# Routing logits as eight more columns of the attention's output product

## The chip, the cores and the metric

The kernel runs on one NeuronCore of one Trainium2 chip. The metric is the device time of one execution in microseconds (us). In the texts below PE is TensorE (its weight loads are listed apart as PEld), DVE is VectorE, ACT is ScalarE, POOL is GpSimd and SP is the engine whose queue issues most transfers. L357 and the like are lines of the kernel.

## The reference, cut to what matters

A cross-attention layer with a tanh gate is followed by a mixture of experts in which each expert chooses its tokens. There are 32 batches of 112 rows of 256 numbers, with 375 context rows of 128 numbers each, 16 heads of 16, and 8 experts.

```
q, k, v = layernorm(x) @ Wq + bq, ctx @ Wk + bk, ctx @ Wv + bv
out = softmax(q k^T / sqrt(16)) v                     # per batch and head
x1  = x + tanh(g_xattn) * (out @ Wo + bo)
xt  = layernorm(x1)                                   # rows of 256 numbers
S   = sigmoid(xt @ Wg).T                              # 8 experts x 3584 tokens
G, I = top_k(S, 896)                                  # per expert
result = x1 + tanh(g_ffn) * scatter_add(experts(xt[I]) * G)
```

The routing logits are xt @ Wg, eight numbers for each row.

## The kernel before

The program has three stages, one after the other: attention, routing, and the experts. The change is in the attention stage, which takes the first 521 us of the span. The order on each engine is written out by hand: each engine has its own program text, and semaphores join them.

**Query steps.** The loop over j = 0 to 7 prepares the queries. Each step takes a group of four batches: statistics and normalisation of x, eight transposes on PE (x_transposes) into two banks pT, two copies to xnT (x_copies, on DVE for the first six groups), and the query product q_product for two halves t. Queries and keys are kept as sums of three bfloat16 parts; q_rest and the later calls of keys subtract the part already taken from what stands in the accumulator, and q_low and k_third on DVE cut off the last part. Four batches get their keys in this loop, and from j = 5 the first score maxima are taken there.

**Main loop.** After it, a step m of the main loop works on several batches at once, in twelve sub-steps u. PE computes transposed scores for batch m+1 (scores_t), which ACT turns into exponentials, and plain scores for the later half of batch m+2's heads and the earlier half of batch m+3's (scores_s, two banks pS in turn), of which DVE takes the maximum (score_max). It also makes the products with the values (weighted), the transposes of batch m's output at u = 2 (L835) and u = 6 (L864), the output product at u = 9 (L891), the keys of batch m+5 (keys, in the bank pK, with DVE's k_third in between), and the values of batch m+2. DVE adds the bias (added), gates and adds x (gated), and runs the second layernorm as eleven small links (layernorm), spread over this step and the next, which end in x2 (L490). SP stores x1 and x2.

**The logits.** In step m, PE transposes x2 of batch m-1 at u = 7 (L877), and ACT copies it to x2T. A step later, at u = 2, PE multiplies it by wg (L828), and ACT copies the eight numbers per row to T.lg. The bank pM[0] is shared by the pieces that A_PIECES lists, in that order, and bank_free makes PE wait for the reader of the piece before:

```
A_PIECES = [(2, lg_copied, -2, 1, 1), (3, v_copied, 2, 2, 1), (6, cct_copied, 0, 1, 1), (7, xt_copied, -1, 1, 1),
            (9, wo_read, 0, 1, 1)]
```

The loop runs from m = FIRST = -1 to m = 33, its last step being there for the last logits alone.

Of the kernel before, what the change touches and what calls it, by code (L numbers as in the profile page):

```python
# [17 lines left out]
TOK = B * LQ  # L18
CAP = TOK * 2 // NE
# [39 lines left out]
def attention(nc, T, w, x, ctx_in, x1_out, xn_out):  # L59


    with ExitStack() as ctx:  # L62
# [5 lines left out]
        def banks(name, n=2):  # L68
# [6 lines left out]
        wo, wg = sb("wo", [128, 2, D]), sb("wg", [128, 2, NE])  # L75
        bq_raw, bq, bk, bo = sb("bq_raw", [128, 2]), sb("bq", [128, 2]), sb("bk", [128, 2]), sb("bo", [LQ, D])
# [23 lines left out]
        xb = [sb(f"xb{i}", [LQ, D]) for i in range(2)]  # L100
        x1 = [sb(f"x1_{i}", [LQ, D]) for i in range(2)]
        x2 = [sb(f"x2_{i}", [LQ, D]) for i in range(2)]
        x2T = sb("x2T", [128, 2 * LQ])
# [32 lines left out]
        xt_ready, xt_copied, lg_ready, lg_copied = sem("xt_ready"), sem("xt_copied"), sem("lg_ready"), sem("lg_copied")  # L136

        FIRST, LAST, G = -1, B + 2, B // 4
# [6 lines left out]
        A_PIECES = [(2, lg_copied, -2, 1, 1), (3, v_copied, 2, 2, 1), (6, cct_copied, 0, 1, 1), (7, xt_copied, -1, 1, 1),  # L145
                    (9, wo_read, 0, 1, 1)]
# [14 lines left out]
        def k_bank(b, t):  # L161
            return pS[0] if b < EARLY_K and t == 1 else pK

# [19 lines left out]
        def _(sp):  # L183
# [31 lines left out]
            sp.dma_start(wq_raw[:], w.Wq.rearrange("(k p) n -> p k n", p=128)).then_inc(wq_loaded, 16)  # L215
            x_group(1)
# [3 lines left out]
            sp.dma_start(wo[:], w.Wo.rearrange("(k p) n -> p k n", p=128)).then_inc(wo_loaded, 16)  # L220
# [3 lines left out]
            sp.dma_start(wg[:], w.Wg.rearrange("(k p) n -> p k n", p=128)).then_inc(wg_loaded, 16)  # L224
# [15 lines left out]
            for m in range(FIRST, LAST):  # L240
# [7 lines left out]
                if live(m + 1):  # L248
                    b = m + 1
                    wait(sp, x1_ready, b - 1)  # L250
                    sp.dma_start(xb[b % 2][:], x[b * LQ:(b + 1) * LQ]).then_inc(xb_loaded[b % 2], 16)
                if live(m - 1):
# [3 lines left out]
                    sp.dma_start(x1_out[rows], x1[b % 2][:]).then_inc(stored[b % 2], 16)  # L256
# [7 lines left out]
        def _(act):  # L264
# [15 lines left out]
            act.dma_start(bo[:], w.bo.partition_broadcast(LQ)).then_inc(bias_loaded, 16)  # L280
# [8 lines left out]
            def k_part(b, t, part):  # L289
                act.wait_ge(k_ready[t], 3 * b + part + 1)  # L290
                if t == 0 and part == 0:
                    wait(act, kst_loaded[(b - 2) % 4], 96 * ((b - 2) // 4 + 1))
                    if b == 0:
                        act.wait_ge(bias_loaded, 5 * 16)
# [56 lines left out]
            for m in range(FIRST, LAST):  # L351
                for u in range(12):
# [7 lines left out]
                    if u == 1 and live(m - 2):  # L360
                        act.wait_ge(lg_ready, m - 1)
                        act.activation(T.lg[:, (m - 2) * NE:(m - 1) * NE], pM[0][0:LQ, 0:NE], ACT.Copy).then_inc(lg_copied, 1)
# [13 lines left out]
                    if u == 7 and live(m - 1):  # L376
                        act.wait_ge(xt_ready, m)
                        act.activation(x2T[:], pM[0][:, 0:2 * LQ], ACT.Copy).then_inc(xt_copied, 1)
# [10 lines left out]
        def _(dve):  # L389
            XS = 12  # L390
# [12 lines left out]
            def x_scale(g):  # L403
# [10 lines left out]
                if g > 0:  # L414
                    dve.sem_inc(rs_ready, 1)

# [39 lines left out]
            def added(b):  # L456
                xo, p = x1[b % 2], b % 2
                if b == 0:
                    dve.wait_ge(gx_ready, 1)
                    dve.wait_ge(bo_done, 1)  # L460
                wait(dve, stored[p], 32 * (b // 2))
                dve.wait_ge(wo_ready, b + 1)
                dve.tensor_tensor(xo[:], pM[0][0:LQ, 0:D], bo[:], ALU.add).then_inc(wo_read, 1)

            def gated(b):
                xo, p = x1[b % 2], b % 2
                dve.wait_ge(wo_read, b + 1)
                dve.wait_ge(xb_loaded[p], 16 * (b // 2 + 1))
                dve.scalar_tensor_tensor(xo[:], xo[:], gx[0:LQ], xb[p][:], ALU.mult, ALU.add).then_inc(x1_ready, 1)

            def x1_statistics(b):
                dve.wait_ge(x1_ready, b + 1)
                dve.bn_stats(stats[:], x1[b % 2][:]).then_inc(ln, 1)

            def layernorm(b, k):
# [9 lines left out]
                elif k == 2:  # L485
                    ins = dve.tensor_scalar(yb, nvh[:].bitcast(I32), 0x7FFFFFFF, 1, ALU.bitwise_and, ALU.logical_shift_right)
# [1246 lines left out]
```

## Time and profile before

| | us |
|---|---|
| three runs | 918.26, 921.96, 922.36 |
| their median | 921.96 |
| span of the profiled execution | 920.0 |
| PE busy in it | 842.9 |
| DVE busy in it | 700.1 |
| ACT busy in it | 576.5 |

The profile gives the span of its own execution, from the first to the last instruction, and no device time beside it; the median of the runs is 1.96 us above that span. Busy times overlap: the engines work side by side, and a large share says that an engine has little idle time, not that each of its instructions is waited for.

### The profile page before, as it was taken

The numbers are of one execution on the slowest core, as the hardware profiler recorded it, in microseconds if no ns is written. First come the engines' busy times: TensorE is split into PE (matmuls) and PEld (weight loads), VectorE is DVE, ScalarE is ACT, GpSimd is POOL, SyncE is SP. The second block draws the span as 40 slices with busy tenths as digits, with TensorE's granted clock in tenths as the row PEclk, the third lists the DMA queues.
The fourth block names the chain that finished last, engine by engine and source line by source line (L and its number), as shares of the span: only waits on it lengthen the run. The fifth ranks groups of instructions, "written<-read, shape, count | busy, mean of one in ns | idle before, by whom it ended". The sixth has DMA issues, their size and how long they took to land. (4 is left out here: it accounts for less than half of the span.)

```text
span 920.0 us, 22337 instructions
## 1 busy us (share of the span) xinstructions
PE 842.9 (92%) x8392; PEld 674.8 (73%) x8392; DVE 700.1 (76%) x1900; ACT 576.5 (63%) x1251; POOL 233.9 (25%) x212
## 2 busy tenths in 40 slices
PE   5989999999999999999999404999999999999995
PEld 3545778778777777777777202888888989898885
DVE  6887898898898888888885685787576767674542
ACT  2656776776776776776766112848494756658471
POOL 4750000000000000000000242076465656654404
PEclk9999999999999999999999655999999999999998
DMA  8835675675675576575531301343526253544303
GB/s 189 202 75 116 138 170 141 145 172 134 151 171 145 140 173 146 138 174 146 120 83 33 114 1 29 115 127 91 128 50 138 48 129 57 138 96 105 35 7 41
DMA packets 96212, 104.64 MB, mean 114 GB/s; under 512 B 11745, under 2 KB 92273, under 8 KB 96113
## 3 DMA queue, kind: packets, MB, share of 16 engines
q1 hardware_dynamic: 84128, 88.50, 38.5%
q0 software_dynamic: 10752, 14.69, 9.5%
q8 instruction: 64, 1.05, 0.5%
q10 hardware_dynamic: 1232, 0.12, 0.1%
q14 instruction: 36, 0.29, 0.1%
HBM read 39.60 MB, written 14.68 MB: 59 GB/s over the span
## 5 line engine op out<-in xcount | busy, mean ns | idle before, releaser
L429 DVE TENSOR_REDUCE a_nm<-a_pS 112x1 f32<-112x375 f32 x512 | 265.4, 542 | 50.4 <-PE a_pS L690 46.9
L287 ACT ACTIVATE a_P<-a_pT 128x448 f32<-128x448 f32 x258 | 139.3, 548 | 61.7 <-PE a_pT L684 60.4
L690 PE MATMUL a_pS<-a_kst,a_qst 96*112 96x375 bf16 x512 | 154.4, 331 | 3.3 <-DVE a_nm L429 2.4
L1640 PE MATMUL e_p<-w2hl,e_hh 128*128 128x512 f32 x440 | 156.9, 397 | 0.0
L684 PEld LDWEIGHTS a_pT<-a_qst,a_kst 98*128 98x128 bf16 x1536 | 110.5, 99 | 41.0 <-issue 10.9
L684 PE MATMUL a_pT<-a_qst,a_kst 98*128 98x112 bf16 x1536 | 133.7, 213 | 2.2 <-ACT a_P L287 1.3
L1642 PE MATMUL e_p<-w2hl,e_hl 128*128 128x256 f32 x440 | 122.9, 279 | 0.0
L1434 POOL DMA_INDIRECT out_dram<-e_y,e_idx x56 | 89.3, 1595 | 110.6 <-ACT e_y L1473 104.6
L1146 POOL MEMSET r_factors<- 128x1 f32 x12 | 0.5, 103 | 458.0 <-POOLq L62 457.8
L1520 DVE TENSOR_TENSOR e_hl<-e_hid,e_hh 128x384 fp32r<-128x384 f32 (+1 forms) x128 | 77.9, 624 | 47.2 <-ACT e_hh L1466 46.3
L1640 PEld LDWEIGHTS e_p<-w2hl,e_hh 128*128 128x128 f32 x440 | 82.5, 187 | 18.6
L1623 PE MATMUL e_p<-e_exh,w1h 128*128 128x512 f32 (+1 forms) x256 | 94.1, 368 | 0.3 <-DVE e_exl L1511 0.3
L1623 PE MATMUL e_p<-e_exh,w1l 128*128 128x512 f32 (+1 forms) x256 | 93.8, 366 | 0.0
L1623 PE MATMUL e_p<-e_exl,w1h 128*128 128x512 f32 (+1 forms) x256 | 93.7, 366 | 0.0
L1473 ACT ACTIVATE e_y<-e_y,e_gate 128x256 f32<-128x256 f32 x55 | 28.0, 509 | 95.2 <-DVE e_y L1541 95.2
L1465 ACT ACTIVATE e_hid<-e_p,e_b1e 128x384 f32<-128x384 f32 (+1 forms) x128 | 81.8, 639 | 8.1 <-PE e_p L1623 1.7
L287 ACT ACTIVATE a_room<-a_pT 128x448 f32<-128x448 f32 x126 | 68.8, 548 | 28.7 <-PE a_pT L684 28.1
L295 ACT ACTIVATE a_kp<-a_pK,a_bk 128x375 bf16<-128x375 f32 x120 | 69.9, 582 | 25.6 <-PE a_pK L722 16.3
L1642 PEld LDWEIGHTS e_p<-w2hl,e_hl 128*128 128x128 f32 x440 | 82.6, 188 | 0.0
L1466 ACT ACTIVATE e_hh<-e_p,e_b1e 128x384 fp32r<-128x384 f32 (+1 forms) x128 | 80.9, 632 | 0.0
L690 PEld LDWEIGHTS a_pS<-a_kst,a_qst 96*112 96x112 bf16 x512 | 59.0, 129 | 26.8 <-DVE a_nm L429 19.4
L1412 POOL DMA_INDIRECT e_ex<-xn_scratch,e_idx x49 | 71.6, 1461 | 17.6 <-issue 12.8
(237 smaller groups left out, 1554.2 us busy)
## 6 DMA issues: line engine op xcount, KB each, us to landing
a_kst<-a_kp SPq DMA_DIRECT2D x192, 192.0 KB, 3.5
w<-in_L_ffn_W_dram SPq DMA_DIRECT2D x16, 1024.0 KB, 7.1
a_qst<-a_qp SPq DMA_DIRECT2D x96, 112.0 KB, 3.6
a_craw<-in_ctx_dram SPq DMA_DIRECT2D x32, 128.0 KB
a_room<-in_x_dram SPq DMA_DIRECT2D x8, 448.0 KB, 6.2
a_xb<-in_x_dram SPq DMA_DIRECT2D x32, 112.0 KB, 2.9
out_dram<-a_x SPq DMA_DIRECT2D x32, 112.0 KB, 1.9
xn_scratch<-a_x SPq DMA_DIRECT2D x32, 112.0 KB, 2.1
```

What stands on the lines that cost most here:

```text
L287: act.activation(P[(4 * b + quad) % 3][:, c, :], pT[u % 2][:, 0:4 * LQ], ACT.Exp).then_inc(exp_done, 1)
L429: dve.tensor_reduce(nm[:, h:h + 1], pS[h % 2][0:LQ, 0:LK], AXX, ALU.max, negate=True).then_inc(s_used, 1)
L684: last = pe.matmul(pT[u % 2][:, j * LQ:(j + 1) * LQ], kst[b % 4][:, h, c * 128:(c + 1) * 128], q_of(b, slice(None), h), start=True, stop=True)
L690: pe.matmul(pS[h % 2][0:LQ, 0:LK], q_of(b, slice(0, ROWS), h), kst[b % 4][0:ROWS, h, 0:LK], start=True, stop=True).then_inc(s_ready, 1)
L1412: pool.indirect_dma_start(out=ex[:, g, :], out_offset=None, in_=xn, in_offset=bass.IndirectOffsetOnAxis(ap=rows[:, g:g + 1], axis=0))\
L1434: pool.indirect_dma_start(out=out, out_offset=bass.IndirectOffsetOnAxis(ap=idx[r % 2][:, g:g + 1], axis=0), in_=y[g][:], in_offset=None, c ...
L1465: act.activation(hid[k % 4][:, 0:n], p1[k % 3][:, 0:n], ACT.Gelu, bias=b1e[:, f:f + 1])
L1466: act.activation(hh[:, f, g0 * 128:g1 * 128], p1[k % 3][:, 0:n], ACT.Gelu, bias=b1e[:, f:f + 1])\
L1520: dve.tensor_tensor(hl[:, f, cols], hid[k % 4][:, 0:n], hh[:, f, cols].bitcast(F32), ALU.subtract).then_inc(hl_done, 1)
L1623: last = pe.matmul(p1[(8 * c + f) % 3][:, 0:n], w[:, k, fs], v[:, k, cols], start=(j == 0), stop=(j == 5))
L1640: pe.matmul(p2[g % 2][:], hh[:, f, rows], T.w2hl[r % 2][:, f].rearrange("p q d -> p (q d)"), start=(f == 0), stop=(f == 7), skip_group_che ...
L1642: last = pe.matmul(p2[g % 2][:, 0:D], hl[:, f, rows], T.w2h[r % 2][:, f, :], start=False, stop=(f == 7), skip_group_check=True)
```

## The change

The layernorm ahead of the logits is taken out of the product. With r the reciprocal standard deviation of a row of x1, the logits are r * (x1 - mean(x1)) @ Wg, and taking the mean off x1 is the same as taking the mean off the columns of Wg (wgc). Since x1 = x + g * (out @ Wo + bo), the product x1 @ wgc is a share of x plus g * out @ (Wo wgc), plus the bias's share. So wo, bo, xb and x1 become 264 columns wide (DX):

- The eight new columns of wo are computed once, in the step m = FIRST: the columns' mean by a product with a matrix of 1/256, four transposes of wo, a product with wgc, and the same for the bias.
- The share of x comes from the query steps: xnT, the transposed normalised x, is multiplied by wg (x_logits, eight matmuls per step); DVE multiplies the result by the standard deviation (sdx, xg).
- The output product, added and gated treat the eight columns with the other 256.
- POOL copies the share of x into xb (x_part), and multiplies the eight columns of x1 by r into T.lg (logits).
- L877, L828, the two copies on ACT and the last step of the loop go.

```diff
-        wo, wg = sb("wo", [128, 2, D]), sb("wg", [128, 2, NE])
+        wo, wg = sb("wo", [128, 2, DX]), sb("wg", [128, 2, NE])
...
-        FIRST, LAST, G = -1, B + 2, B // 4
+        FIRST, LAST, G = -1, B + 1, B // 4
...
-        A_PIECES = [(2, lg_copied, -2, 1, 1), (3, v_copied, 2, 2, 1), (6, cct_copied, 0, 1, 1), (7, xt_copied, -1, 1, 1),
-                    (9, wo_read, 0, 1, 1)]
+        A_PIECES = [(3, v_copied, 2, 2, 1), (6, cct_copied, 0, 1, 1), (9, wo_read, 0, 1, 1)]
...
+            sp.dma_start(wg[:], w.Wg.rearrange("(k p) n -> p k n", p=128)).then_inc(wg_loaded, 16)
             x_group(1)
...
+            act.dma_start(bo_raw[:], w.bo.rearrange("(k p) -> p k", p=128),
+                          allow_slow_non_contiguous=True).then_inc(bias_loaded, 16)
...
+            def x_part(b):
+                pool.wait_ge(xg_read, b // 4 + 1)
+                wait(pool, x1_ready, b - 1)
+                pool.tensor_copy(xb[b % 2][:, D:DX], xg[:, b, :]).then_inc(xe_set, 1)
+
+            def logits(b):
+                pool.wait_ge(ln, 11 * b + 11)
+                pool.tensor_scalar(T.lg[:, b * NE:(b + 1) * NE], x1[b % 2][:, D:DX], y[:], None, ALU.mult).then_inc(lg_done, 1)
...
+            def x_logits(g):
...
+                wait(pe, xg_read, g)
+                for b in range(4):
+                    for k in range(2):
+                        last = pe.matmul(x_bank(g)[0:LQ, b * NE:(b + 1) * NE], xnT[:, k, b * LQ:(b + 1) * LQ], wg[:, k, :],
+                                         start=(k == 0), stop=(k == 1))
+                last.then_inc(xg_ready, 1)
...
                 q_product(j, 1)
+                x_logits(j)
                 early_s(2, 3)
                 q_rest(j, 1, 0)
...
-                    if u == 2 and live(m - 2):
-                        bank_free(m, A_PIECES, 2)
-                        pe.wait_ge(xt_copied, m - 1)
...
-                        for k in range(2):
-                            last = pe.matmul(pM[0][0:LQ, 0:NE], x2T[:, k * LQ:(k + 1) * LQ], wg[:, k, :], start=(k == 0),
-                                             stop=(k == 1))
-                        last.then_inc(lg_ready, 1)
...
+                    if u == 5 and m == FIRST:
+                        pe.wait_ge(v_copied, 3)
+                        pe.wait_ge(mean_set, 1)
+                        for k in range(2):
+                            last = pe.matmul(pM[0][:, 0:NE], mean_of[:], wg[:, k, :], start=(k == 0), stop=(k == 1))
+                        last.then_inc(wg_mean, 1)
...
-                    if u == 7 and live(m - 1):
-                        bank_free(m, A_PIECES, 7)
-                        pe.wait_ge(x2_ready, m)
+                    if u == 7 and m == FIRST:
+                        pe.wait_ge(wgc_ready, 1)
                         for k in range(2):
-                            last = pe.transpose(pM[0][:, k * LQ:(k + 1) * LQ], x2[(m - 1) % 2][:, k * 128:(k + 1) * 128],
-                                                T.ident[0:LQ, 0:LQ])
-                        last.then_inc(xt_ready, 1)
+                            for r in range(2):
+                                last = pe.transpose(pM[0][:, r * D + k * 128:r * D + (k + 1) * 128],
+                                                    wo[:, k, r * 128:(r + 1) * 128], T.ident[:])
+                        last.then_inc(wot_ready, 1)
...
-                            last = pe.matmul(pM[0][0:LQ, 0:D], ccT[:, k * LQ:(k + 1) * LQ], wo[:, k, :], start=(k == 0),
+                            last = pe.matmul(pM[0][0:LQ, 0:DX], ccT[:, k * LQ:(k + 1) * LQ], wo[:, k, :], start=(k == 0),
...
+                    if u == 9 and m == FIRST:
+                        pe.wait_ge(wot_copied, 1)
+                        for k in range(2):
+                            for r in range(2):
+                                last = pe.matmul(pM[0][:, k * NE:(k + 1) * NE], woT[:, r, k * 128:(k + 1) * 128], wgc[:, r, :],
+                                                 start=(r == 0), stop=(r == 1))
+                        last.then_inc(wog_ready, 1)
...
+                    if u == 11 and m == FIRST:
+                        pe.wait_ge(bv_ready, 2)
+                        pe.wait_ge(wog_copied, 1)
+                        for j, (lhs, rhs) in enumerate([(bv_wide[:, k, :], wo[:, k, D:DX]) for k in range(2)] +
+                                                       [(bo_wide[:, k, :], wgc[:, k, :]) for k in range(2)]):
+                            last = pe.matmul(pM[0][0:LQ, 0:NE], lhs, rhs, start=(j == 0), stop=(j == 3))
+                        last.then_inc(bog_ready, 1)
```

The order of PE's instructions in the second query step (j = 1) of the kernel before. A row names line, operation, output, the two operands and the output's shape; a_room holds the normalised x, a_qp the query parts, a_cT the transposed context:

```order
L657 MATMUL a_pO<-a_xnT,a_wq 128x448 x2
L720 MATMUL a_pK<-a_cT,a_wk 128x375
L657 MATMUL a_pM<-a_xnT,a_wq 128x448 x2
L662 MATMUL a_pO<-a_qp,a_negb 128x448
L722 MATMUL a_pK<-a_kp,a_negb 128x375
L720 MATMUL a_pS<-a_cT,a_wk 128x375
L649 MATMUL a_pT<-ident,a_room 128x112 x8
```

The same step on PE in the changed kernel:

```order
L704 MATMUL a_pO<-a_xnT,a_wq 128x448 x2
L781 MATMUL a_pK<-a_cT,a_wk 128x375
L704 MATMUL a_pM<-a_xnT,a_wq 128x448 x2
L715 MATMUL a_pS<-a_wg,a_xnT 112x8 x8
L721 MATMUL a_pO<-a_qp,a_negb 128x448
L783 MATMUL a_pK<-a_kp,a_negb 128x375
L781 MATMUL a_pS<-a_cT,a_wk 128x375
L696 MATMUL a_pT<-ident,a_room 128x112 x8
```

Eight matmuls stand anew between the second query product and the next group's transposes, and everything behind them on PE comes after them.

A steady step on PE in the kernel before, from u = 2 to the second keys product, and from the first values product at u = 7 to the output product at u = 9. The maxima's scores are L690, the transposed scores L684:

```order
L690 MATMUL a_pS<-a_kst,a_qst 112x375 x2
L828 MATMUL a_pM<-a_wg,a_x2T 112x8 x2
L835 MATMUL a_pM<-ident,a_O 112x128 x4
...
L701 MATMUL a_pO<-a_P,a_V 32x112 x12
L877 MATMUL a_pM<-ident,a_x_0 128x112 x2
L684 MATMUL a_pT<-a_qst,a_kst 128x112 x4
L733 MATMUL a_pM<-identb,a_mm 32x112
L690 MATMUL a_pS<-a_kst,a_qst 112x375
L684 MATMUL a_pT<-a_qst,a_kst 128x112 x4
L690 MATMUL a_pS<-a_kst,a_qst 112x375
L891 MATMUL a_pM<-a_wo,a_ccT 112x256 x2
```

The same places on PE in the changed kernel:

```order
L749 MATMUL a_pS<-a_kst,a_qst 112x375 x2
L889 MATMUL a_pM<-ident,a_O 112x128 x4
...
L760 MATMUL a_pO<-a_P,a_V 32x112 x12
L743 MATMUL a_pT<-a_qst,a_kst 128x112 x4
L794 MATMUL a_pM<-identb,a_mm 32x112
L749 MATMUL a_pS<-a_kst,a_qst 112x375
L743 MATMUL a_pT<-a_qst,a_kst 128x112 x4
L749 MATMUL a_pS<-a_kst,a_qst 112x375
L953 MATMUL a_pM<-a_wo,a_ccT 112x264 x2
```

L828 and L877 are gone, and the output product is eight columns wider; the rest stands as it stood.

POOL in the changed kernel, behind its last memset, with the semaphores that each instruction waits for:

```order
L671 COPY a_xb<-a_xg 112x8 [waits a_xg_read]
L675 TENSOR_SCALAR lg<-a_x_0,a_y 112x8 [waits a_ln]
L671 COPY a_xb<-a_xg 112x8 [waits a_x1_ready,a_xg_read]
L675 TENSOR_SCALAR lg<-a_x_1,a_y 112x8 [waits a_ln]
```

Before, POOL had no instruction in the main loop; now it has these two for each batch.

## Rows read from the trace of the kernel before

**Rows 1.** The page, busy us of each engine, its share of the span, instructions.

```profile
PE 842.9 (92%) x8392; PEld 674.8 (73%) x8392; DVE 700.1 (76%) x1900; ACT 576.5 (63%) x1251; POOL 233.9 (25%) x212
```

**Rows 2.** Windows: us; busy PE, PEld, DVE, ACT, POOL; PEclk; DMA share; GB/s.

```profile
27.23:34.47 7.24, 7.00 (x29) 3.79 (x29) 6.16 (x21) 4.94 (x11) 3.63 (x4) 1.00 0.80 204
75.80:89.00 13.20, 12.43 (x178) 8.80 (x177) 9.84 (x21) 9.33 (x21) 0.00 (x0) 1.00 0.40 82
300.00:313.76 13.76, 13.76 (x193) 10.80 (x192) 12.08 (x38) 10.12 (x25) 0.00 (x0) 1.00 0.60 153
```

**Rows 3.** Timeline of a steady step: start, duration, engine, line, records, [idle before <- releaser].

```profile
103.23 0.54 ACT L357 ACTIVATE a_O<-a_pO 128x448 f32<-128x448 f32 x1
...
305.25 0.32 PE L690 MATMUL a_pS<-a_kst,a_qst 96*112 96x375 bf16 x1
305.61 0.55 DVE L429 TENSOR_REDUCE a_nm<-a_pS 112x1 f32<-112x375 f32 x1 [0.38 <-PE a_pS L690]
...
312.40 0.60 DVE L453 SCALAR_TENSOR_TENSOR a_kp<-a_pK,a_bk,a_kp 128x375 bf16<-128x375 f32 x1
313.05 0.30 PEld L720 LDWEIGHTS a_pK<-a_cT,a_wk 128*128 128x128 f32 x2 [0.39 <-DVE a_kp L453]
...
319.01 0.32 PE L690 MATMUL a_pS<-a_kst,a_qst 96*112 96x375 bf16 x1
319.37 0.55 DVE L429 TENSOR_REDUCE a_nm<-a_pS 112x1 f32<-112x375 f32 x1 [0.38 <-PE a_pS L690]
...
460.96 0.54 ACT L357 ACTIVATE a_O<-a_pO 128x448 f32<-128x448 f32 x1
```

**Rows 4.** Timeline of the same step: the two removed pieces on PE.

```profile
310.40 0.47 PE L828 MATMUL a_pM<-a_wg,a_x2T 128*112 128x8 f32 x4
310.52 0.34 PE L828 MATMUL a_pM<-a_wg,a_x2T 128*112 128x8 f32 x2
310.72 0.63 PE L835 MATMUL a_pM<-ident,a_O 128*112 128x128 f32 x4
...
316.89 0.41 PE L877 MATMUL a_pM<-ident,a_x 112*128 112x112 f32 x2
317.13 0.36 PE L684 MATMUL a_pT<-a_qst,a_kst 98*128 98x112 bf16 x4
```

**Rows 5.** Timeline of a query step, PE and DVE.

```profile
29.61 1.67 PE L657 MATMUL a_pM<-a_xnT,a_wq 128*128 128x448 f32 x4
31.11 0.35 PE L662 MATMUL a_pO<-a_qp,a_negb 128*128 128x448 bf16 x1
32.09 0.93 PE L649 MATMUL a_pT<-ident,a_room 112*128 112x112 f32 x8
32.67 1.16 DVE L176 COPY a_xnT<-a_pT 128x448 f32<-128x448 f32 x2 [0.91 <-PE a_pT L649]
34.48 0.30 PEld L657 LDWEIGHTS a_pO<-a_xnT,a_wq 128*128 128x128 f32 x2 [0.41 <-DVE a_qp L423]
```

**Rows 6.** Timeline: DVE beside POOL, and DVE ahead of a score in a steady step.

```profile
30.64 0.41 DVE L418 TENSOR_SCALAR a_room<-a_room,a_xmv,a_xrs 112x256 f32<-112x256 f32 x1
...
60.77 2.65 POOL L616 MEMSET a_kst<- 2x3072 int32 x1
62.12 1.46 DVE L418 TENSOR_SCALAR a_room<-a_room,a_xmv,a_xrs 112x256 f32<-112x256 f32 x1
...
314.94 0.17 DVE L436 TENSOR_TENSOR a_mm<-a_nm,a_mm 112x16 bf16<-112x16 f32 x1
...
315.92 0.33 PE L690 MATMUL a_pS<-a_kst,a_qst 96*112 96x375 bf16 x1
```

**Rows 7.** Timeline near the end of the attention stage.

```profile
511.15 0.51 PE L877 MATMUL a_pM<-ident,a_x 112*128 112x112 f32 x2 [0.45 <-ACT a_ccT L371]
512.10 1.62 PE L891 MATMUL a_pM<-a_wo,a_ccT 128*112 128x256 f32 x3 [0.45 <-ACT a_x2T L378]
...
518.63 0.43 SPq L257 DMA_DIRECT2D xn_scratch<-a_x  x1
```

More of the change, by code:

```diff
@@ L18 @@
 TOK = B * LQ
+DX = D + NE
+G_X = B // 4
 CAP = TOK * 2 // NE
@@ L99, in attention @@
         ccT = sb("ccT", [128, 2 * LQ])
-        xb = [sb(f"xb{i}", [LQ, D]) for i in range(2)]
-        x1 = [sb(f"x1_{i}", [LQ, D]) for i in range(2)]
+        xb = [sb(f"xb{i}", [LQ, DX]) for i in range(2)]
+        x1 = [sb(f"x1_{i}", [LQ, DX]) for i in range(2)]
         x2 = [sb(f"x2_{i}", [LQ, D]) for i in range(2)]
-        x2T = sb("x2T", [128, 2 * LQ])
         stats, mv = sb("stats", [LQ, 6]), sb("mv", [LQ, 2])
@@ L162, in k_bank, with x_bank @@
             return pS[0] if b < EARLY_K and t == 1 else pK
+        def x_bank(g):
+            return pS[1] if g <= EARLY_K else pK
         def by_pair(q):
@@ L255, in _ @@
                     rows = slice(b * LQ, (b + 1) * LQ)
-                    sp.dma_start(x1_out[rows], x1[b % 2][:]).then_inc(stored[b % 2], 16)
+                    sp.dma_start(x1_out[rows], x1[b % 2][:, 0:D]).then_inc(stored[b % 2], 16)
                     sp.dma_start(xn_out[rows], x2[b % 2][:]).then_inc(stored[b % 2], 16)
@@ L375, in _ @@
                         k_part(m + 5, 1, 1)
-                    if u == 7 and live(m - 1):
-                        act.wait_ge(xt_ready, m)
-                        act.activation(x2T[:], pM[0][:, 0:2 * LQ], ACT.Copy).then_inc(xt_copied, 1)
+                    if u == 8 and m == FIRST:
+                        act.wait_ge(wot_ready, 1)
+                        act.activation(woT[:].rearrange("p k n -> p (k n)"), pM[0][:], ACT.Copy).then_inc(wot_copied, 1)
                     if u == 9 and live(m + 2):
@@ L485, in layernorm @@
                 elif k == 2:
+                    wait(dve, lg_done, b)
                     ins = dve.tensor_scalar(yb, nvh[:].bitcast(I32), 0x7FFFFFFF, 1, ALU.bitwise_and, ALU.logical_shift_right)
@@ L576, in _ @@
                 links(m - 1, 10, 11)
+                if m == FIRST:
+                    dve.wait_ge(wg_mean, 1)
+                    dve.tensor_tensor(wgc[:], wg[:], pM[0][:, 0:NE].unsqueeze(1).to_broadcast([128, 2, NE]), ALU.subtract)\
+                       .then_inc(wgc_ready, 1)
                 if m == B:
@@ L627, in _ @@
                 pool.memset(kp[i][:, :, :, LK:KPAD], 0.0).then_inc(pads_set, 1)
+            pool.memset(mean_of[:], 1.0 / D).then_inc(mean_set, 1)
             for g in range(1, G):
@@ L635, in _ @@
                     pool.memset(V[g - 1][:, :, :, DK:DK + 1], 1.0).then_inc(v_set, 1)
+            def x_part(b):
[5 more added lines that the diff above has]
+                pool.tensor_scalar(T.lg[:, b * NE:(b + 1) * NE], x1[b % 2][:, D:DX], y[:], None, ALU.mult).then_inc(lg_done, 1)
+            x_part(0)
+            x_part(1)
+            for b in range(B):
+                logits(b)
+                if live(b + 2):
+                    x_part(b + 2)
         @block.tensor
@@ L798, in _ @@
                     for k in range(2):
-                        last = pe.matmul(pK[0:LQ, 0:D], bv_wide[:, k, :], wo[:, k, :], start=(k == 0), stop=(k == 1))
+                        last = pe.matmul(pK[0:LQ, 0:D], bv_wide[:, k, :], wo[:, k, 0:D], start=(k == 0), stop=(k == 1))
                     last.then_inc(bo_ready, 1)
```

64 lines of the change are left out of this document (44 added, 20 removed).

## The prediction

> **What bounds the kernel now.** I read the busy times first [rows 1]: TensorE (PE) is busy for 92% of the span and VectorE (DVE) for 76%. Those are averages over the stages. So I read three stretches in which the change acts [rows 2]: a query step (27.23 to 34.47), the first step of the main loop (75.80 to 89.00) and a steady step (300.00 to 313.76). The last shows PE busy for all of its 13.76 us and DVE for 12.08. Taken alone this says that any work taken from PE shortens the step. The timeline says something narrower.
>
> In the timeline of one steady step [rows 3] DVE begins head 5's maximum at 305.61 and runs on without a wait to L453, at 312.40. PE, which started that head at 305.25, works beside it, reaches L720 too early, and waits 0.39 us for L453. From L720 at 313.05 PE then runs without a wait to the next head 5, at 319.01, and DVE's next maximum of that head starts at 319.37. So a step is a stretch that DVE sets (305.61 to 313.05 with the hand-over, 7.44 us), one that PE sets (313.05 to 319.01, 5.96 us) and a hand-over of 0.36: 13.76. The copies of L357 at 103.23 and at 460.96 are 26 steps apart: 357.73 / 26 = 13.76 us, the same.
>
> In a query step [rows 5] the two engines take turns: the transposes L649 follow PE's other work, the copies L176 wait 0.91 us for them, and the next step's L657 waits for DVE after that. No wait there names a transfer.
>
> **Removed from a batch.** Two pieces of PE work go: two transposes (L877) and two logits matmuls (L828). L877 stands in the stretch that PE sets: 316.89 to the next start at 317.13 [rows 4], 0.24 us, and that comes off the step. L828 stands in the other one: 310.40 to 310.72, 0.32 us, in front of the 0.39 us wait for L453. Taken away, it makes that wait 0.71 us and nothing shorter. ScalarE's two copies were on neither stretch. Added in the same step: eight columns on 256 in the output product and on two DVE operations. A DVE operation of 256 columns took 0.41 us [rows 6], so eight more are 0.013 each; for the product I take as much twice, since it is two matmuls. Net per steady step: 0.24 less some 0.05, -0.20 us (bounds -0.15 and -0.25: PE may find the next exponential a little late, or the added columns may cost nothing). Over 26 steps: **-5.2**.
>
> The last steps of the loop have no new keys, so no L453 in the middle, and there both pieces may count: each gives between 0.20 and 0.24 + 0.32 - 0.05 = 0.51. I take 0.37 for four of them, 1.5 us. In the very last one the output product at 512.10 waited for the copy behind L877 at 511.15 [rows 7]; it starts 0.95 us sooner. Together **-2.4** (bounds -1.5 and -3.2). The attention stage closes on the store of x2, whose issue on the SP queue takes 0.43 us [rows 7], and not on the last logits, so the logits' dropping out at the end gives nothing more. All that the change can win is then 7.6 us.
>
> **Added in the query steps.** Each gets eight matmuls with eight columns of output and a 128 x 112 stationary operand, between L657 and L662. A float32 matmul leaves two records, so 16 per step. L828 has the same shape with the same operands' sizes: its four records took 0.32 us, the last two 0.20 (310.52 to 310.72) [rows 4]; the eight transposes L649, a record each, are shown with 0.93 us, the tail of the last included [rows 5], so under 0.12 each. I take 0.08 to 0.10 a record, 1.28 to 1.60 a step. Between these, 1.45, since in a run of them no other work stands between the loads of weights. They stand ahead of L649 on PE, the copies wait for L649, and so the whole step moves: 8 x 1.45 = **+11.6** (bounds +10.2 and +12.8). DVE's two small operations per step (four numbers a row; 32 numbers a row) go where it waits 0.91 us already, and that wait becomes longer, so I cost them at nothing; if the cover were gone they would be two operations of at most 0.17 us each (L436's size [rows 6]), 0.3 us a step.
>
> The Trainium skill, "TensorE: Matmul & The Clock Gate", section "Back-to-back issue gap", gives about 60 cycles, some 25 ns at full clock, between matmuls of up to 64 columns when taken alone. By that the 16 would take 0.4 us a step and 3.2 us in all, and with the sum below the change would come to -2.1 us, a time of 920. The rows of L828 speak against it here, with four times as much for one record.
>
> **Added in the first step of the main loop.** The mean of the gate's weights (two matmuls, 4 records), four transposes of the output weights, then 8 and 8 records for the eight new columns and for their bias: 24 instructions of the kinds above at 0.08 to 0.10, about 2.2 us. PE is busy for 12.43 of the 13.20 us in that step [rows 2], so at most 0.77 could fall into gaps; against that stand four hand-overs to DVE and ScalarE and back, each of the size of the 0.36 us above. I take **+2.3** (bounds +1.5 and +3.3). At the start one more transfer is issued ahead of the second group of x, and one on ScalarE's queue: at 0.43 us an issue [rows 7], between nothing and +0.5; I take nothing, as x_group(1) is used a step later.
>
> **Added beside the steps.** GpSimd (POOL), idle in the main loop, gets a copy and a multiplication of 112 x 8 for each batch, and two waits are added: DVE's gating waits for the copy, made a step earlier, and its third layernorm link waits for the multiplication of the batch before. Behind both stand the maxima on which PE waits, but both are due several microseconds before. Nothing.
>
> **The sum.** +11.6 + 2.3 - 5.2 - 2.4 = +6.3 us. The profiled execution has a span of 920.0 and the page gives no more of it; the median of the runs, 921.96, is 1.96 above. 920.0 + 6.3 + 1.96 = 928.3; I say **928**. With all bounds one way: +10.2 + 1.5 - 6.5 - 3.2 = +2.0, or 924; the other way +12.8 + 3.3 + 0.5 - 3.9 - 1.5 = +11.2, or 933.
>
> **Rivals.**
> PE is the bound everywhere. Then both pieces come back in every step: 30 x 0.51 + 0.95 = 16.3 us, net -2.4, and the time is 919.6: no change, with the gain and the cost nearly equal. For it speaks PE's 13.76 of 13.76; against it the 0.39 us that L720 waits, and DVE's 7 us without a pause ahead of it. It decides as soon as DVE's stretch is shorter than PE's work beside it, that is if DVE had 0.4 us less to do there. 0.12.
>
> The query steps hide the new matmuls. If transfers or DVE set their length, the 11.6 falls away and the time is 921.96 + 2.3 - 7.6 = 916.7: faster. For it: the DMA engines are at 0.80 and DVE at 6.16 of 7.24 [rows 2]. Against it: DVE's 0.91 us wait is for PE, and PE is busy for 7.00. It needs PE to wait for over 1 us in a step now, and it is idle for 0.24. 0.08.
>
> POOL's two operations hold up DVE. A DVE operation that takes 0.41 us (L418 at 30.64) took 1.46 at 62.12, beside a POOL memset that ran from 60.77 to 63.42, and ended only with it [rows 6]. The multiplication becomes due as the last small link ends, just as L436 (314.94) is to run; behind that stand two maxima, and PE's L690 at 315.92, without slack. If each batch loses L436's own 0.17 us there, it is 30 x 0.17 = 5.1 us more, and the time is 933.4. Against it: the POOL operations are short (8 of 256 columns), and this stretch of DVE has room of 13.76 - 12.08 = 1.68 us. The Trainium skill, "SBUF — State Buffer", on the two sides of SBUF, says that DVE and GpSimd share one pair of ports, held for a whole instruction by the one that comes first; the row at 62.12 agrees. 0.13.
>
> **Chances.** My own case, 924 to 933 around 928, has 0.60; I put three fifths of it above 926.6. The 0.07 that the named cases leave is for what I don't see, 0.05 of it slower and 0.02 faster. One half per cent (4.6 us) is about what a measurement of this kernel can tell from no change. Faster by more, below 917.4: the hidden matmuls, 0.08 + 0.02 = 0.10. Within: the first rival and two fifths of my own case, 0.12 + 0.24 = 0.36. Slower: the rest of it and POOL's, 0.36 + 0.13 + 0.05 = 0.54. The range is 920 to 934: it takes in my own bounds, POOL's 933.4 and most of the first rival.
>
> **What would show it.** In the profile after: eight matmuls in each query step taking 1.3 to 1.6 us, and a query step of 8.7 us in place of 7.24; steady steps of 13.56; L720's wait at about 0.7 us in place of 0.39; a first step some 2 us longer; and the attention stage ending some 6 us later. The prediction is wrong if the steady step is 13.3 or less (PE was the bound), if the query steps stay near 7.3, or if the steady step has not become shorter although L877 is gone, with a wait of DVE or PE behind POOL in its place.

## The result, and the profile after

The changed kernel takes 929.36 us (median of 4 runs, 928.15 to 930.6), the kernel before 920.11 (4 runs, 917.55 to 922.36). The ratio is 1.0101, with a 95% interval of 1.0079 to 1.0122: about 1% slower, as forecast (928, range 920 to 934). The profiled execution has a span of 928.6 us against 920.0. The forecast stood on 921.96, the median of the first three runs of the kernel before; on 920.11 the same +6.3 would have made 926.4. The change itself, +9.25 us by the medians and +8.6 by the spans, is larger than the forecast's +6.3.

The table takes both traces apart at the same events: the first query product, the first transposed scores, and the copies of O on ScalarE, of which there are 32. The last column is the term of the prediction's sum.

| stretch | before | after | difference | forecast |
|---|---|---|---|---|
| start, to the first query product | 11.94 | 12.11 | +0.17 | 0 |
| query steps, to the first transposed scores | 63.86 | 76.09 | +12.23 | +11.6 |
| first step, to the first copy of O | 14.01 | 19.02 | +5.01 | +2.3 |
| 26 steps, to the 27th copy of O | 357.43 | 352.54 | -4.89 | -5.2 |
| last steps, to the start of routing | 73.95 | 69.84 | -4.11 | -2.4 |
| routing and experts | 398.8 | 399.0 | +0.2 | 0 |
| span | 920.0 | 928.6 | +8.6 | +6.3 |

Here are the windows of the changed kernel that answer to [rows 2]: a query step, the last query step, the first step up to the first copy of O, and a steady step (us; busy PE, PEld, DVE, ACT, POOL; PEclk; DMA share; GB/s):

```profile
30.40:39.14 8.74, 8.51 (x45) 5.40 (x45) 6.55 (x23) 5.08 (x11) 3.98 (x4) 1.00 0.87 202
78.54:88.20 9.66, 9.26 (x39) 4.63 (x40) 6.78 (x16) 2.67 (x5) 0.00 (x0) 0.85 0.56 125
88.20:107.22 19.02, 18.41 (x207) 14.08 (x206) 10.90 (x26) 10.30 (x23) 0.00 (x0) 0.80 0.26 59
300.00:313.56 13.56, 13.40 (x187) 10.15 (x187) 12.13 (x37) 9.82 (x25) 0.44 (x2) 1.00 0.65 154
```

The query step is 1.5 us longer, with PE busy 1.51 us more. The first step stands out in a column other than the busy times: PEclk is 0.80 (and 0.85 in the last query step), that is, part of it ran at the lower of the clock's two levels (1.2 GHz in place of 2.4). It was 1.00 before [rows 2].

The timeline of a query step shows where the matmuls went and who waits, as in [rows 5], with DVE's two new operations (L424 and L429):

```profile
32.77 1.67 PE L704 MATMUL a_pM<-a_xnT,a_wq 128*128 128x448 f32 x4
34.28 1.65 PE L715 MATMUL a_pS<-a_wg,a_xnT 128*112 128x8 f32 x16
34.28 1.55 PEld L715 LDWEIGHTS a_pS<-a_wg,a_xnT 128*112 128x112 f32 x15 [0.20 <-issue]
...
35.09 0.19 DVE L424 TENSOR_TENSOR a_sdx<-a_xve,a_xrs 112x4 f32<-112x4 f32 x1 [0.15 <-DVE a_xrs L420]
35.78 0.35 PE L721 MATMUL a_pO<-a_qp,a_negb 128*128 128x448 bf16 x1
...
36.03 0.19 DVE L429 TENSOR_TENSOR a_xg<-a_pS,a_sdx 112x32 f32<-112x32 f32 x1 [0.75 <-PE a_pS L715]
...
36.76 0.93 PE L696 MATMUL a_pT<-ident,a_room 112*128 112x112 f32 x8
37.34 1.16 DVE L185 COPY a_xnT<-a_pT 128x448 f32<-128x448 f32 x2 [1.12 <-PE a_pT L696]
```

From L715's first start to L721 it is 1.50 us for 16 records, 0.094 each. DVE's copies wait for L696 as before, 1.12 us in place of 0.91, and ahead of them DVE now waits 0.75 us for L715. Its two new operations take 0.19 us each and stand between these waits, so they add nothing to the step; PE's 1.50 us lengthen it in full.

And the steady step, as in [rows 3], with POOL's two operations:

```profile
302.24 0.30 POOL L675 TENSOR_SCALAR lg<-a_x,a_y 112x8 f32<-112x8 f32 x1 [13.12 <-DVE a_y L512]
302.49 0.19 POOL L671 COPY a_xb<-a_xg 112x8 f32<-112x8 f32 x1
...
306.18 0.33 PE L749 MATMUL a_pS<-a_kst,a_qst 96*112 96x375 bf16 x1
306.54 0.55 DVE L444 TENSOR_REDUCE a_nm<-a_pS 112x1 f32<-112x375 f32 x1 [0.41 <-PE a_pS L749]
...
313.35 0.60 DVE L468 SCALAR_TENSOR_TENSOR a_kp<-a_pK,a_bk,a_kp 128x375 bf16<-128x375 f32 x1
...
314.00 0.19 PEld L781 LDWEIGHTS a_pK<-a_cT,a_wk 128*128 128x128 f32 x1 [0.39 <-DVE a_kp L468]
...
319.75 0.32 PE L749 MATMUL a_pS<-a_kst,a_qst 96*112 96x375 bf16 x1
```

Head 5's score starts at 306.18 and again at 319.75, 13.57 us later. DVE's stretch from head 5's maximum to the keys product is 314.00 - 306.54 = 7.46 us (7.44 before), and PE's from there to the next head 5 is 319.75 - 314.00 = 5.75 (5.96 before). The gain is all in the second, where L877 stood.

### The profile page after: what moved, and what is told of

Read it like the earlier page. It is cut to its first block and busy times, and to the rows that moved or that the text cites. A ratio compares the mean times of both kernels' runs of the same rounds, so it can differ in the third digit from the quotient of the medians.

```text
span 928.6 us, 22292 instructions
## 1 busy us (share of the span) xinstructions
PE 844.4 (91%) x8352; PEld 669.2 (72%) x8352; DVE 702.2 (76%) x1920; ACT 567.7 (61%) x1188; POOL 251.8 (27%) x277
## 5 line engine op out<-in xcount | busy, mean ns | idle before, releaser
L749 PE MATMUL a_pS<-a_kst,a_qst 96*112 96x375 bf16 x512 | 157.2, 337 | 4.5 <-DVE a_nm L444 1.9
L743 PEld LDWEIGHTS a_pT<-a_qst,a_kst 98*128 98x128 bf16 x1536 | 108.5, 99 | 46.1 <-issue 12.4
L675 POOL TENSOR_SCALAR lg<-a_x,a_y 112x8 f32<-112x8 f32 x32 | 10.4, 326 | 440.8 <-DVE a_y L512 440.8
```

The costliest lines, as they stand in the source:

```text
L743: last = pe.matmul(pT[u % 2][:, j * LQ:(j + 1) * LQ], kst[b % 4][:, h, c * 128:(c + 1) * 128], q_of(b, slice(None), h), start=True, stop=True)
L749: pe.matmul(pS[h % 2][0:LQ, 0:LK], q_of(b, slice(0, ROWS), h), kst[b % 4][0:ROWS, h, 0:LK], start=True, stop=True).then_inc(s_ready, 1)
```

## The experiments

Beside each time stands its ratio to runs of the kernel before on the same chip. "Step" is the distance of two copies of O in the steady part of the profiled execution: 13.76 us before, 13.56 after.

**L828 alone.** ScalarE's copy reads other data, so that L828 can go:

```diff
-        A_PIECES = [(2, lg_copied, -2, 1, 1), (3, v_copied, 2, 2, 1), (6, cct_copied, 0, 1, 1), (7, xt_copied, -1, 1, 1),
+        A_PIECES = [(3, v_copied, 2, 2, 1), (6, cct_copied, 0, 1, 1), (7, xt_copied, -1, 1, 1),
...
-                        act.wait_ge(lg_ready, m - 1)
-                        act.activation(T.lg[:, (m - 2) * NE:(m - 1) * NE], pM[0][0:LQ, 0:NE], ACT.Copy).then_inc(lg_copied, 1)
+                        act.wait_ge(x2_ready, m - 1)
+                        act.activation(T.lg[:, (m - 2) * NE:(m - 1) * NE], x2[m % 2][:, 0:NE], ACT.Copy).then_inc(lg_copied, 1)
...
-                            last = pe.matmul(pM[0][0:LQ, 0:NE], x2T[:, k * LQ:(k + 1) * LQ], wg[:, k, :], start=(k == 0),
```

> The kernel before, without the two logits matmuls L828: ScalarE copies the first eight columns of x2 into the logits instead, so the routing is another one; L877 and its copy stay. My account (a step is a stretch that DVE sets and one that PE sets, and L828 stands in the first): the steady step stays at 13.76 us, the wait of L720 for L453 grows from 0.39 to about 0.7, and only the last steps gain, about 1 us in all: 919 where the kernel before has 920. The rival (PE is the bound everywhere): 0.32 us less per step, 13.44, and 910.

Measured: 919.41 us, ratio 1.0002 (0.9988 to 1.0016), a step of 13.76. The removed 0.32 us of PE's work is worth nothing, so PE is not the bound there. The timeline of PE in this run says where the 0.32 us went, which was not quite where I had put it:

```profile
309.90 0.60 PE L826 MATMUL a_pM<-ident,a_O 128*112 128x128 f32 x4
310.55 0.37 PE L690 MATMUL a_pS<-a_kst,a_qst 96*112 96x375 bf16 x1
...
312.14 0.32 PE L690 MATMUL a_pS<-a_kst,a_qst 96*112 96x375 bf16 x1
312.55 0.30 PEld L720 LDWEIGHTS a_pK<-a_cT,a_wk 128*128 128x128 f32 x2 [0.39 <-DVE a_kp L453]
```

The wait printed at L720 is still 0.39. It belongs to the weight load, and PE's own pause between the score ahead of it and L720 is 312.55 - 312.14 = 0.41 us from start to start, against 0.32 before (312.73 to 313.05). Most of the rest went to the score of head 12: it now starts 0.65 us after the transposes of O ahead of it, 0.46 before ([rows 4] has their start, 310.72). These are the same two scores in the kernel before:

```profile
311.18 0.32 PE L690 MATMUL a_pS<-a_kst,a_qst 96*112 96x375 bf16 x1
...
312.73 0.33 PE L690 MATMUL a_pS<-a_kst,a_qst 96*112 96x375 bf16 x1
```

**L877 alone.** The logits matmuls take ccT for all batches but the last:

```diff
-                    if u == 7 and live(m - 1):
-                        act.wait_ge(xt_ready, m)
+                    if u == 7 and m == B:
+                        act.wait_ge(xt_ready, 1)
...
+                        rows_of = x2T if m == B + 1 else ccT
                         for k in range(2):
-                            last = pe.matmul(pM[0][0:LQ, 0:NE], x2T[:, k * LQ:(k + 1) * LQ], wg[:, k, :], start=(k == 0),
+                            last = pe.matmul(pM[0][0:LQ, 0:NE], rows_of[:, k * LQ:(k + 1) * LQ], wg[:, k, :], start=(k == 0),
...
-                    if u == 7 and live(m - 1):
-                        bank_free(m, A_PIECES, 7)
+                    if u == 7 and m == B:
+                        pe.wait_ge(lg_copied, m - 1)
```

> The kernel before, without the two transposes L877 and their copy for all batches but the last: the logits matmuls take ccT, the transposed attention output, in place of the transposed x2, so the logits are others. L877 stands in the stretch that PE sets: the steady step becomes 13.52 us by my account, and 26 of them and the tail make about 7 us, 913 where the kernel before has 920. The rival (PE is the bound everywhere) gives the same for this piece, 13.51; together with the run without L828 it says whether the two pieces weigh alike. If neither piece moved the step, DVE would be the bound everywhere.

Measured: 911.29 us, ratio 0.9905 (0.9891 to 0.992), a step of 13.52. The 0.24 us of L877 comes off every step, 0.32 us of L828 off none: the two pieces don't weigh alike, and the account by stretches holds. The time fell by about 2 us more than I had; the profiled execution has no stretch at the low clock in the attention stage until its last steps, where the kernel before has two, and its query steps, in which nothing was changed, take 61.91 us against 63.86. I count no more than the step here.

**The query steps' matmuls taken out of the changed kernel.** DVE's product that reads them (L429) goes too, and POOL sets their result to zero.

```diff
                 q_product(j, 1)
-                x_logits(j)
...
+            pool.memset(xg[:], 0.0).then_inc(xg_read, 1)
```

> The changed kernel without the matmuls of the query steps and the DVE product that reads them; the share of x in the logits is set to zero, so the routing is another one. The columns of the first step, the wide output product and POOL's operations stay. My account (PE's matmuls there add in full to a chain in which PE and DVE take turns): the query steps go back from 8.75 to 7.25 us, 12 us less in all, 917 where the changed kernel has 929; the steady step stays at 13.56. If they were partly hidden, less: 921 for a third. If the stretch of half clock that the changed kernel shows from 85 to 95 us belongs to them too, it goes as well, and some 3 us more: 914.

Measured: 917.23 us, ratio 0.9967 (0.9949 to 0.9985). The query steps take 64.68 us in place of 76.09, 11.4 less, and a step of the loop stays at 13.57. The first step takes 16.06 us, 2.05 more than the kernel before, and its clock is at 1.00 throughout. So the computation in the first step costs 2.05 us, not 5.0, and the other 3 us went with the small matmuls. The run as a whole is 12.3 us faster than the changed kernel by the ratios and 13.4 by the spans, and not 11.4 + 3, since its first query product starts 1.11 us later (13.22 against 12.11). Apart from the query steps the change is a small gain.

**POOL's operations four times.**

```diff
+                for i in range(3):
+                    pool.tensor_copy(more[:, 1, b % 2, i], xg[:, b, :])
...
                 pool.wait_ge(ln, 11 * b + 11)
+                for i in range(3):
+                    pool.tensor_scalar(more[:, 0, b % 2, i], x1[b % 2][:, D:DX], y[:], None, ALU.mult)
```

> The changed kernel with POOL's two operations of each batch made four times each, the extra ones into a scratch tile. If POOL's operations hold up DVE in each step, by the 0.17 us that I priced or by anything near it, three times as many add at least as much again to each step: a steady step of 13.7 us or more, and 934 or more. If they find room: 13.56, and 929.

Measured: 931.82 us, ratio 1.0121 (1.0086 to 1.0156), which overlaps that of the changed kernel, and a step of 13.56. The profile shows POOL busy from 304.81 to 306.58 in a step, 1.8 us in place of 0.4, and the step does not feel it: POOL's operations hold up nothing that the loop waits for. Of the 2.5 us by which its span exceeds that of the changed kernel (931.1 against 928.6), 1.7 stand ahead of the first query product (13.84 against 12.11).

**The first step's computation taken out of the changed kernel.** The eight columns of wo and bo are set to zero on POOL, and the products, transposes and copies of the first step go:

```diff
-            pool.memset(mean_of[:], 1.0 / D).then_inc(mean_set, 1)
+            pool.memset(wo[:, :, D:DX], 0.0).then_inc(mean_set, 1)
+            pool.memset(bo[:, D:DX], 0.0).then_inc(mean_set, 1)
```

> The changed kernel without the computation of the eight columns in the first step of the main loop: these columns and their bias are set to zero, so the logits hold the share of x alone. I priced that computation at 2.3 us; the traces show the stretch from the first transposed scores to the first copy of O 5.0 us longer, with the clock at half for most of it. If the 2.3 us is right and the half clock is apart from it, this run is 2.3 us faster, 927. If the 5 us are all the computation's, 924.

Measured: 926.73 us, ratio 1.0075 (1.0049 to 1.01), some 2.4 us under the changed kernel by the ratios (0.0026 x 920). The step in question takes 17.47 us with a clock of 0.76: without its computation it still is 3.5 us longer than before. So the slow clock is apart from this computation. The total is no good measure of its price, though: the first step is 1.55 us shorter than in the changed kernel (17.47 against 19.02), though more of it ran at the low clock (an estimate from the clocks of 0.76 and 0.80: 8.4 us against 7.6, worth 0.4), so some 2 us; and the query steps, where the two kernels have the same instructions, are 1.85 us shorter (74.24 against 76.09). Most of that is in the sixth of them, with the same 54 records on PE; here it is in the changed kernel, then in this run:

```profile
58.41:69.86 11.45, 11.14 (x54) 7.17 (x54) 6.66 (x24) 4.96 (x12) 5.69 (x5) 0.87 0.13 36
```

```profile
57.90:67.81 9.91, 9.61 (x54) 6.57 (x54) 6.54 (x24) 4.96 (x12) 5.59 (x5) 1.00 0.16 38
```

A short stretch at the low clock stands at this place in eight of the eleven profiles, that of the kernel before among them, and not in this one.

**Operands swapped.** The same time of PE in the query steps, filled with two matmuls of 448 columns in place of eight of 8, whose result nothing reads:

```diff
-                for b in range(4):
-                    for k in range(2):
-                        last = pe.matmul(x_bank(g)[0:LQ, b * NE:(b + 1) * NE], xnT[:, k, b * LQ:(b + 1) * LQ], wg[:, k, :],
-                                         start=(k == 0), stop=(k == 1))
+                for k in range(2):
+                    last = pe.matmul(x_bank(g)[0:NE, 0:4 * LQ], wg[:, k, :], xnT[:, k, :], start=(k == 0), stop=(k == 1))
```

> The changed kernel with the operands of the query steps' matmuls swapped: the gate's weights are stationary (8 columns) and xnT moves through (448 columns), two matmuls in place of eight; nothing reads the result, and the share of x in the logits is zero. A record of that size takes 0.375 us in the query product L657 (1.50 us for four), so PE's time per step stays at 1.5 us, and the query steps at 8.75. If it is the small matmuls that bring the stretch of half clock from 85 to 95 us, it goes, and the run is some 3 us faster than the changed kernel, 926; if it comes with the longer query steps whatever fills them, it stays, and 929.

Measured: 927.94 us, ratio 1.0081 (1.0067 to 1.0096), a span of 926.2. These are the windows of its last query step and of its first step up to the first copy of O:

```profile
78.58:88.20 9.62, 8.66 (x27) 3.09 (x28) 6.52 (x15) 2.67 (x5) 0.00 (x0) 1.00 0.55 123
88.20:104.27 16.07, 15.30 (x207) 11.95 (x206) 10.96 (x26) 10.20 (x23) 0.00 (x0) 1.00 0.32 71
```

The last query step is as long as in the changed kernel (9.62, 9.66), the clock stays at 1.00, and the first step takes 16.07 us in place of 19.02. The four records take 1.6 us a step, and the middle query steps 8.95, a little over my 8.75. So it is the small matmuls that bring the low clock, not the longer steps. DVE's product that reads them (L429, 0.19 us a step) went with them in both runs without them; that it has no part in this was not tested by itself. The run as a whole is 1.8 us under the changed kernel by the ratios (0.0020 x 920) and 2.4 by the spans, and not the 3 that I had: the first query product starts 0.74 us later (12.85 against 12.11), and the part behind the last copy of O takes 0.9 us longer, at a lower clock (see the last steps below).

**L877 moved, in the complete kernel before.** Three places were tried, since my account said that PE has room in DVE's stretch. First, to the end of u = 11:

```diff
-        A_PIECES = [(2, lg_copied, -2, 1, 1), (3, v_copied, 2, 2, 1), (6, cct_copied, 0, 1, 1), (7, xt_copied, -1, 1, 1),
-                    (9, wo_read, 0, 1, 1)]
+        A_PIECES = [(2, lg_copied, -2, 1, 1), (3, v_copied, 2, 2, 1), (6, cct_copied, 0, 1, 1), (9, wo_read, 0, 1, 1),
+                    (11, xt_copied, -1, 1, 1)]
...
-                    if u == 7 and live(m - 1):
-                        bank_free(m, A_PIECES, 7)
...
+                    if u == 11 and live(m - 1):
+                        bank_free(m, A_PIECES, 11)
```

> The kernel before, complete, with L877 and its copy moved from u = 7 to the end of u = 11, that is out of the stretch that PE sets and into the one that DVE sets, where PE waits 0.39 us per step; the bank pM[0] passes from the output product to it and from it to L828. My account: the steady step falls by the 0.24 us of L877, to 13.52, the wait of L720 falls from 0.39 to about 0.15, and the time to about 914, faster than both kernels. The rival (PE is the bound everywhere): the same work in another place, 13.76 and 920.

Measured: 917.95 us, ratio 0.9975 (0.9964 to 0.9986), a step of 13.72: only 0.04 us of the 0.24. The two timelines, first the kernel before and then this one, show the score of head 8 on PE and the two DVE operations around it:

```profile
308.43 0.53 PE L690 MATMUL a_pS<-a_kst,a_qst 96*112 96x375 bf16 x2
308.90 0.15 DVE L484 TENSOR_SCALAR a_nvh<-a_mv 112x1 f32<-112x1 f32 x1
308.97 0.54 DVE L429 TENSOR_REDUCE a_nm<-a_pS 112x1 f32<-112x375 f32 x1
```

```profile
308.27 0.41 PE L903 MATMUL a_pM<-ident,a_x 112*128 112x112 f32 x2
308.52 0.48 PE L690 MATMUL a_pS<-a_kst,a_qst 96*112 96x375 bf16 x2
308.74 0.15 DVE L484 TENSOR_SCALAR a_nvh<-a_mv 112x1 f32<-112x1 f32 x1
308.88 0.55 DVE L429 TENSOR_REDUCE a_nm<-a_pS 112x1 f32<-112x375 f32 x1
```

Before, head 8's score starts 308.43 - 305.25 = 3.18 us after head 5's, in time for a DVE that goes straight on. Here head 5's score stands at 305.10, head 8's 3.42 us later, and its maximum, 0.36 us behind it, is set by PE. DVE's k_third (L453) starts 6.98 us after the maximum of head 5 (305.46 to 312.44), where it was 6.79 (305.61 to 312.40): of these 0.19 us, 0.07 are lost ahead of the maximum of head 8 and the rest ahead of that of head 10. The stretch is DVE's, but PE feeds it just in time.

Second, behind the scores of heads 10 and 11 (L828 of a batch comes a step later, and from m = 26 on the old order holds):

```diff
+                        if m > TURN:
+                            x2_logits(m - 2)
+                        else:
+                            if live(m - 3):
+                                x2_logits(m - 3)
+                            x2_transposes(m - 2)
```

> The kernel before, complete, with L877 moved to u = 2 of the next step, right behind L828 and so behind the scores of heads 10 and 11, for all steps with new keys (to m = 26); L828 of a batch comes a step later there. The move to the end of u = 11 had given 0.04 us of 0.24 per step, and its trace shows the score of head 8 there 0.24 us later after head 5 than before, with DVE's maximum waiting for it: the stretch that I called DVE's has no room at that place. By this account all of PE's room in that stretch lies behind head 11, where L720 waits 0.39 us. Then this run has a steady step of 13.52 us, a wait of L720 of about 0.15, and 913 to 914. If the wait of L720 is not room that other work can take, or if the longer run of pieces in pM[0] holds up the values' product, the step stays at 13.7 or more, and 918 or more.

Measured: 917.68 us, ratio 0.9968 (0.9956 to 0.998), a step of 13.72 again. The timeline of its keys chain, on three engines:

```profile
310.00 0.32 PE L740 MATMUL a_pK<-a_kp,a_negb 128*128 128x375 bf16 x1
310.36 0.57 ACT L300 ACTIVATE a_kp<-a_pK,a_bk 128x375 bf16<-128x375 f32 x1 [0.34 <-PE a_pK L740]
311.04 0.61 DVE L471 SCALAR_TENSOR_TENSOR a_kp<-a_pK,a_bk,a_kp 128x375 bf16<-128x375 f32 x1
```

The keys' subtraction (L722 before, here L740) stands behind L877. It starts 6.29 us after head 5's score (303.71) where it was 6.10, ScalarE's cut waits for it, and k_third on DVE waits for the cut: 7.33 us after head 5 in place of 7.15 ([rows 3]: 312.40 - 305.25). What the step won in one stretch it lost in the other.

Third, behind that subtraction and right ahead of L720, into the bank pO:

```diff
+                    if u == 3 and live(m - 2) and m <= TURN:
+                        x2_transposes(m - 2, pO)
                     if u == 3 and live(m + 5):
                         keys(m + 5, 1, 0)
```

> The kernel before, complete, with L877 moved once more: to u = 3, right ahead of the keys product L720 and behind the one before it (L722), into the bank pO, which is free there; again for all steps with new keys, with L828 of a batch a step later. The run with L877 behind head 11 had a steady step of 13.72 us: its trace shows L722, which stands behind L877 there, 0.24 us later, then ScalarE's cut of the keys, then the last part k_third on DVE 0.10 late. If that chain is what took the gain back, only a place behind L722 has room, and there L877 takes 0.24 us out of a wait of some 0.15 (from the end of the score ahead of L720 to L720's start): the stretch grows by about 0.1 in place of the 0.2 that the step lost at the other two places, a steady step of about 13.6 us, and 915 to 917. If no room is there, 13.72 again.

Measured: 915.97 us, ratio 0.9946 (0.9928 to 0.9965), a step of 13.54, better than the 13.6 that I had. The timeline around L720, here L741:

```profile
309.06 0.60 DVE L472 SCALAR_TENSOR_TENSOR a_kp<-a_pK,a_bk,a_kp 128x375 bf16<-128x375 f32 x1
309.39 0.33 PE L709 MATMUL a_pS<-a_kst,a_qst 96*112 96x375 bf16 x1
309.56 0.36 PE L777 MATMUL a_pO<-ident,a_x 112*128 112x112 f32 x2
309.75 0.86 PE L741 MATMUL a_pK<-a_cT,a_wk 128*128 128x375 f32 x2
```

L877 (L777 here) takes 0.19 us from its start to that of L741, and fills the pause in which PE waited for k_third. L741 starts 0.36 us behind the score ahead of it, where L720 started 0.32 behind its own, so 0.04 of the 0.24 is lost there; the step as a whole is 0.22 us shorter. This is the complete kernel before with two transposes in another place, and it is faster than both kernels.

## Why the prediction was right

**The stretches.** The step, forecast at 13.56 us, came out at 13.56. That L828 gives nothing and L877 gives 0.24 us is shown by the runs without the one and without the other (13.76 and 13.52). The sum over 26 steps is 0.3 us smaller, most of it because the first of those counted in the table was no shorter than before (13.42 us then, 13.44 after). The first rival, PE as the bound everywhere, needed both pieces in every step, and falls with the run without L828. One detail was wrong: I read the 0.39 us at L720 as room of PE, which should grow to 0.7. It is 0.39 in the changed kernel too (L781 at 314.00). It is a wait of the weight load, and part of it is the hand-over from DVE; PE's own pause was smaller, and the freed time was spread over two pauses. The first two places for L877 show it: at them 0.2 us more work of PE in DVE's stretch cost 0.2 us.

**The query steps.** Forecast +11.6 us, measured +12.23, and 11.4 by the run without the matmuls. 0.094 us a record lies between my bounds of 0.08 and 0.10, and the step moved as a whole. The query steps hid nothing, which was the second rival. The Trainium skill, "TensorE: Matmul & The Clock Gate", section "LDWEIGHTS (loading the stationary operand)", gives the time of a weight load as the number of its columns over 1.2 in nanoseconds; an estimate by it for 112 columns is 93 ns, and the trace agrees in the distance from one record to the next, 0.094 us, though it shows each load with 0.18 us, overlapping the next (L715, 15 loads in 1.55 us). The same page of the Trainium skill has a row of some 25 ns for up to 64 columns in its section "Back-to-back issue gap", which the prediction cites; these matmuls took almost four times that.

**The first step.** This term was mis-sized: forecast +2.3, measured +5.0. The computation itself took 2.05 us (16.06 against 14.01, both at the full clock), and the run without it fits that. The other 3 us are PE at the lower clock. I had named no such term; that it belongs to the matmuls of eight columns, together with the DVE product that reads them, is shown by the run with swapped operands, and by the traces: all three kernels with them (the changed one, POOL four times, without the first step's computation) have it at this place, and none of the eight without.

**The last steps.** Forecast -2.4, measured -4.1, and here too the clock is in it. The windows below run from the 31st copy of O to the last, and from that to the start of routing. The first pair is the kernel before; the second is the run with L877 behind head 11, which keeps the old order in these steps; the third is the changed kernel; the single line is the run with swapped operands, which has the changed kernel's instructions here.

```profile
498.42:508.11 9.69, 9.20 (x154) 7.64 (x154) 3.32 (x14) 6.67 (x16) 0.00 (x0) 0.82 0.10 28
508.11:521.19 13.08, 6.38 (x26) 4.13 (x26) 7.97 (x28) 2.35 (x8) 0.00 (x1) 0.62 0.12 35
```

```profile
497.03:505.58 8.55, 8.00 (x154) 6.40 (x154) 3.34 (x14) 6.39 (x17) 0.00 (x0) 1.00 0.10 30
505.58:517.63 12.05, 5.36 (x26) 3.69 (x26) 7.95 (x28) 2.35 (x8) 0.00 (x0) 0.71 0.14 39
```

```profile
510.28:518.28 8.00, 7.26 (x146) 5.62 (x146) 3.35 (x13) 6.01 (x15) 0.57 (x2) 1.00 0.11 31
518.28:529.60 11.32, 2.12 (x10) 1.23 (x10) 7.98 (x28) 1.21 (x3) 1.12 (x2) 0.83 0.14 41
```

```profile
515.29:527.52 12.23, 3.07 (x10) 1.67 (x10) 7.99 (x28) 1.22 (x3) 1.12 (x2) 0.63 0.13 39
```

The same 154 records take 9.69 us where part of them ran at the low clock and 8.55 at the full one, so 1.1 us of the kernel before are the clock's there; with the same 10 records the second stretch takes 12.23 us at a clock of 0.63 and 11.32 at 0.83, which is 0.9 more. At like clocks the change gives 0.55 us in the first stretch (8.55 to 8.00), 0.85 in the second (13.08 to 12.23) and 0.67 in the four steps ahead of them (51.18 to 50.51): 2.1 us, inside the prediction's bounds of 1.5 and 3.2. The other 2 us are the clock's. The prediction named no such term, and its 0.95 us for the very last step was read from rows that ran in part at the low clock (508.11 to 521.19, 0.62).

**What was luck.** The sum left the clock out twice: some 3 us against the change in the first step, and some 2 us for it in the last ones. These nearly cancel. The rest of the nearness of 928 to 929.36 is the base of 921.96, 1.85 us above the median of the four runs.

**POOL.** The third rival priced a delay of 0.17 us a step. The row shows 0.30 and 0.19 us of POOL work per batch, and the step is the 13.56 that was forecast without such a delay. Four times as much changed nothing in it. No run here shows that the two engines never hold each other up: a small delay of DVE's in the second stretch would not be seen, since DVE has room there.

## What to carry to other kernels

A busy share of 100% does not say that work taken away shortens the step: find the two or three points where one engine hands over to the other, and ask in which stretch the removed instruction stands. The same points decide where work can be put: what the change won per step, at a price of 17 us elsewhere, could be had by moving two transposes behind the last instruction that feeds the other engine. The matmuls of eight columns cost 0.094 us a record here, about the distance from one of their weight loads to the next, and behind the last row of them the clock fell.

## What the runs showed of the hardware that was not expected

The clock. After the last eight-column matmuls (82.30 to 83.80) the changed kernel's granted clock fell for about 10 us, as this window of it shows; PE was busy at the time, 9.42 of 9.86 us:

```profile
85.37:95.23 9.86, 9.42 (x36) 5.24 (x36) 6.54 (x14) 3.71 (x8) 0.00 (x0) 0.50 0.65 131
```

With 448 moving columns in place of 8, and the same PE time, the clock stayed at 1.00 there. The same sixteen records stand in all eight query steps, and behind the first seven no stretch of this length follows; what sets the last one apart stays open. The price was about 3 us in the first step alone (19.02 against 16.07), more than that step's own computation.
